# A fused two-layer tower: Q's and K's operands spread in the order in which their parts are finished

## The chip, the cores and the metric

One core of a Trainium2 chip runs the whole program. The metric is the time of one execution in microseconds of device time, the median of several runs.

## What is computed

The reference takes x of shape (2, 1024, 256, 4) through five stages, each but the first added to the running h of shape (2, 1024, 256):

```
h = tok(x)                              # depthwise causal convolution, read out
h = h + attention(layernorm(h))         # 16 heads of 64, rotary, causal softmax
h = h + experts(layernorm(h))           # top-1 of 8 experts
h = h + linear_attention(layernorm(h))  # over the heads
h = h + gated_linear(layernorm(h))      # two top-32 branches
```

Only the attention is touched. For each head, with q and k rotated:

```
scores  = q k^T / 8,  -inf above the diagonal
pattern = softmax(scores)
out     = sum over heads of (pattern v) W_O + b_O
```

## The kernel before, in words

**Pairs and steps.** The 16 heads are worked off as 8 pairs; a loop pass (`pair`) holds one pair `hp` for both batch rows b of 1024 tokens. The first and the last pass are written out, the six between run in a loop whose body holds two. Each pass has 24 steps, 12 for each batch row. On TensorE a step s computes the score tiles of step s + 2 (`scores`, L1712) and the product with V of step s - 2 (`times_V`, L1735); ScalarE takes exponents into P (L934) and casts them to PT_hi (L942); VectorE subtracts, PT_lo = P - PT_hi (`low`, L1271).

**Precision.** A 32-bit number is held as an fp16 high part plus an fp16 low part. q's high and low part are stacked on 128 partitions in Q2, and k's high part stands twice in K2, so that one matmul gives (q_hi + q_lo) k_hi. A second one, Kz times Qz, adds k_lo q_hi; a spare row of Qz holds the shift, the negative row maximum, against a row of ones in Kz. (Kz lies in the tile XN, whose name the profile shows.)

**Work beside the steps.** The table `BESIDE` (L420) gives every step a few further units by hand. `qk` m (m = 0 to 7) projects 512 tokens for the next pair: even m are Q, odd m are K, and m // 2 is the block of tokens, so m = 0 to 3 belong to the first batch row and 4 to 7 to the second. `max` is a tile of the maxima pass: TensorE computes scores from Q2 and K2 alone (`tile_scores`, L1690 to 1706), VectorE reduces them (`tile_max`, L1256) and at the end of 18 tiles takes the top scores (L1264). The next pair's 18 tiles of the first batch row begin at step 11 (("max", 1, 0) and ("max", 1, 1), at step 12 two more); those of the second begin at step 20. Side units go round over three PSUM banks, so a tile waits for the reduction of the one three units before.

**The rotation** (`rotate`, L725). ScalarE copies a block out of PSUM (L921), VectorE swaps partners (L1223), GpSimd multiplies by cosine and sine (L733, L736), VectorE adds (`rotated`, L1229), GpSimd casts to `hi` (L744, counter `qk_hi_ready`) and subtracts the low part into `lo_q` or `lo_k` (L748, counter `qk_lo_ready`, which starts at 1). So in each batch row Q's second block is finished before K's second block, and each block's high part before its low part.

**The spread** (`spread`, L574 to 588, SyncE's queue). For each batch row, twelve transfers of 128 KB, six per head, bring the parts from `hi`, `lo_q` and `lo_k` into the halves of Q2, K2, Qz and Kz of the other parity. All stand behind the wait for K's last high and low part, and all count on one counter per batch row:

```
sp.wait_ge(qk_hi_ready, NQK * hp + 4 * b + 4)
sp.wait_ge(qk_lo_ready, NQK * hp + 4 * b + 5)
```

`tile_scores` and `scores` on TensorE and, before it rotates the next pair, GpSimd (L760) wait until the counter says that all twelve have landed.

**SyncE's order in a pass** (L605 to 618): weights of the next pair (`load_proj`), the shift rows of the second batch row (L596), w_o (L613), the spread of the first batch row, that of the second, the shift rows of the next pair's first batch row. The queue works strictly in this order. Ahead of the first pass the prologue spreads both batch rows; there VectorE does the low parts and the sine (L1236 to 1250) and then 18 maxima in one go.

Of the kernel before, what the change touches and what calls it, by code (L numbers as in the profile page):

```python
# [18 lines left out]
B, T, D, DV, TAPS = 2, 1024, 256, 4, 4  # L19
# [47 lines left out]
def build(nc, ins, where, out):  # L67
    f32, f16, bf16 = mybir.dt.float32, mybir.dt.float16, mybir.dt.bfloat16
    ALU, ACT, AX = mybir.AluOpType, mybir.ActivationFunctionType, mybir.AxisListType
    ctx = ExitStack()  # L70
    with ctx:
        def sem(name):
            return ctx.enter_context(nc.semaphore(name))
# [45 lines left out]
        with ExitStack() as st:  # L119
            rope = sb("rope", [128, 2, T], stack=st)  # L120
            w_in = sb("w_in", [128, 2, KC, 128], stack=st)
            w_qk = sb("w_qk", [128, 2, KC, 128], stack=st)
            w_v = sb("w_v", [128, KC, 128], stack=st)
            w_qk16 = sb("w_qk16", [128, 2, 2, KC, 128], f16, st)
# [150 lines left out]
        biases_in = sem("biases_in")  # L275
        bq_scaled = sem("bq_scaled")
        wqk_permuted = sem("wqk_permuted")
        wqk_sorted = sem("wqk_sorted")
        wqk_hi_ready = sem("wqk_hi_ready")
        wv_hi_ready = sem("wv_hi_ready")  # L280
        wv_split = sem("wv_split")
        x16_hi_ready = sem("x16_hi_ready")
        qk_projected = sem("qk_projected")
# [9 lines left out]
        rest_zeroed = sem("rest_zeroed")  # L293
        ones_set = sem("ones_set")
        operands_stacked = [sem(f"operands_stacked{k}") for k in range(2)]
        tiles_scored = sem("tiles_scored")
        row_max_ready = sem("row_max_ready")
        top_score_ready = sem("top_score_ready")
# [228 lines left out]
        def alone(eng):  # L527

            eng.sem_inc(passed[eng.engine], 1)
# [4 lines left out]
        def _(sp):  # L534
# [38 lines left out]

            def spread(hp, par, b):  # L574

                sp.wait_ge(qk_hi_ready, NQK * hp + 4 * b + 4)
                alone(sp)
                sp.wait_ge(qk_lo_ready, NQK * hp + 4 * b + 5)
                alone(sp)
                tok = slice(b * T, (b + 1) * T)  # L580
                for h in range(2):
                    own, other = slice(64 * h, 64 * h + 64), slice(64 - 64 * h, 128 - 64 * h)
                    sp.dma_start(Q2[own, par, h, tok], hi[own, 0, tok]).then_inc(operands_stacked[b], 16)
                    sp.dma_start(Q2[other, par, h, tok], lo_q[own, tok]).then_inc(operands_stacked[b], 16)
                    sp.dma_start(K2[own, par, h, tok], hi[own, 1, tok]).then_inc(operands_stacked[b], 16)
                    sp.dma_start(K2[other, par, h, tok], hi[own, 1, tok]).then_inc(operands_stacked[b], 16)
                    sp.dma_start(Qz[own, par, h, tok], hi[own, 0, tok]).then_inc(operands_stacked[b], 16)
                    sp.dma_start(Kz[own, par, h, tok], lo_k[own, tok]).then_inc(operands_stacked[b], 16)

            def place_shift(hp, par, b):  # L590

# [90 lines left out]
        def _(pool):  # L682
# [19 lines left out]
            def permute(hp):  # L702

                pool.wait_ge(wqk_in, 64 * hp + 64)
                pool.wait_ge(qk_projected, NQK * hp + 1)
                alone(pool)
                for j, sc in enumerate((1.0 / SCALE, 1.0)):
                    src = w_in[:, j, :, :].rearrange("p c (h f q r) -> p (c h) f q r", h=2, f=2, q=2)
                    dst = w_qk[:, j, :, :].rearrange("p c (h q f r) -> p (c h) q f r", h=2, f=2, q=2)
                    for f in range(2):  # L710
                        last = nc.gpsimd.tensor_scalar(dst[:, :, :, f, :], src[:, :, f, :, :], sc, 0.0, ALU.mult, ALU.add)
                last.then_inc(wqk_sorted, 1)
                pool.wait_ge(wqk_sorted, hp + 1)
                alone(pool)
                nc.gpsimd.tensor_scalar(w_qk16[:, 0, :, :, :], w_qk[:], 1.0, 0.0, ALU.mult, ALU.add).then_inc(wqk_hi_ready, 1)
                pool.wait_ge(wqk_hi_ready, hp + 1)
                nc.gpsimd.tensor_tensor(w_qk16[:, 1, :, :, :], w_qk[:], w_qk16[:, 0, :, :, :], ALU.subtract).then_inc(wqk_permuted, 1)
                pool.wait_ge(wv_in, 32 * hp + 32)
                pool.wait_ge(v_projected, NV * hp + 1)
                alone(pool)  # L720
                nc.gpsimd.tensor_scalar(w_v16[:, 0, :, :], w_v[:], 1.0, 0.0, ALU.mult, ALU.add).then_inc(wv_hi_ready, 1)
                pool.wait_ge(wv_hi_ready, hp + 1)
                nc.gpsimd.tensor_tensor(w_v16[:, 1, :, :], w_v[:], w_v16[:, 0, :, :], ALU.subtract).then_inc(wv_split, 1)

            def rotate(hp, first=False):  # L725
# [30 lines left out]
            def pair(hp, par, first, last):  # L756
                if not last:
                    permute(hp + 1)
                    for b in range(2):
                        pool.wait_ge(operands_stacked[b], 192 * hp + 192)  # L760
                    rotate(hp + 1)

            over_pairs(pool, pair)
# [842 lines left out]
        def _(pe):  # L1606
# [83 lines left out]
            def tile_scores(hp, par, k, at):  # L1690
                b, h, u = k // 18, k // 9 % 2, k % 9
                if k % 18 == 0:
                    pe.wait_ge(operands_stacked[b], 192 * hp + 192)
                    if b == 1:
                        pe.wait_ge(operands_stacked[0], 192 * hp + 192)
                mine = CELLS[4 * u:4 * u + 4]
                for q in sorted({c[0] for c in mine}):
                    ks = [c[1] for c in mine if c[0] == q]
# [13 lines left out]
            def scores(hp, par, s):  # L1712
# [1 line left out]
                n, parts, _ = STEPS[s]  # L1714
                b, G, h = SUMS[n]
                if s in (0, 12):
                    pe.wait_ge(operands_stacked[b], 192 * hp + 192)
                    pe.wait_ge(shift_in[b], 32 * hp + 32)
                mine = units_of(s)
                for k, q, w, at in parts:  # L1720
# [369 lines left out]
```

## Time and profile before

| | us |
|---|---|
| median of 3 runs (lowest to highest) | 1471.81 (1470.79 to 1474.5) |
| the profiled execution | 1467.45 |
| its span in the trace | 1465.6 |
| busy: TensorE / VectorE / ScalarE / GpSimd | 1137.6 / 1018.4 / 694.4 / 560.8 |
| mean granted TensorE clock, share of 2.4 GHz | 0.883 |

Busy time is an average over stages: the attention's passes run from about 136 to 792 us of the span, the rest belongs to other stages. The span is that of one execution in the trace; the profiled execution's own time is 1.85 us more, and the median of the runs is 4.36 us above that. Seven passes spread operands for a next pair, so the same place comes seven times; the rows speak of it as the first to the seventh stall and pass. PE is TensorE, PEld its weight load, DVE VectorE, ACT ScalarE, POOL GpSimd, SPq SyncE's queue. In a timeline each row is start, duration, engine, line, operation, output <- input, count, and in brackets the idle time of the engine just before and what ended it. An operand's final digit is dropped in names: Q and K are Q2 and K2.

### The profile page before, as it was taken

The numbers are of one execution on the slowest core, as the hardware profiler recorded it, in microseconds if no ns is written. First come the engines' busy times: TensorE is split into PE (matmuls) and PEld (weight loads), VectorE is DVE, ScalarE is ACT, GpSimd is POOL, SyncE is SP. The second block draws the span as 40 slices with busy tenths as digits, with TensorE's granted clock in tenths as the row PEclk, the third lists the DMA queues.
The fourth block names the chain that finished last, engine by engine and source line by source line (L and its number), as shares of the span: only waits on it lengthen the run. The fifth ranks groups of instructions, "written<-read, shape, count | busy, mean of one in ns | idle before, by whom it ended". The sixth has DMA issues, their size and how long they took to land.

```text
span 1465.6 us, 34845 instructions
## 1 busy us (share of the span) xinstructions
PE 1137.6 (78%) x11474; PEld 807.0 (55%) x11475; DVE 1018.4 (69%) x2172; ACT 694.4 (47%) x1514; POOL 560.8 (38%) x597
## 2 busy tenths in 40 slices
PE   6775888888797888888897409999927999967766
PEld 5742565665555656565575207777715666643333
DVE  6788878778788878878876341111136888857997
ACT  2331656565666656666687603333313333343332
POOL 7242837648275673827500060000062333303331
PEclk9976999899998989999999759999968999975675
DMA  4514120312203022220300780111030000000000
GB/s 139 198 43 97 36 62 7 72 32 48 57 12 80 13 48 57 48 55 5 88 2 12 220 293 30 32 32 34 24 105 1 0 0 0 1 0 8 14 18 18
DMA packets 72010, 75.05 MB, mean 51 GB/s; under 512 B 34916, under 2 KB 53479, under 8 KB 71751
## 3 DMA queue, kind: packets, MB, share of 16 engines
q1 hardware_dynamic: 69240, 66.16, 16.5%
q0 software_dynamic: 2640, 7.21, 1.4%
q8 instruction: 75, 1.23, 0.4%
q14 instruction: 55, 0.45, 0.1%
HBM read 37.89 MB, written 10.22 MB: 33 GB/s over the span
## 4 chain that ended last, share of the span: by engine, by line
issue 28%; PE 25%; DVE 23%; POOL 6%; DVEq 5%; ACT 5%; SPq 5%; DMA 3%; POOLq 0%; ACTq 0%
DVE row_max L1256 6%; DVE PT_lo L1271 4%; PE banks L1666 4%; PE banks L1747 3%; PE banks L1950 2%; PE banks L1728 2%; PE banks L1701 2%; PE banks L1729 2%; PE banks L1763 2%; POOL sorted_x L767 2%; DVE Lr L1575 2%; DVE AT_lo L1482 2%; ACT AT_hi L1076 1%; DVE m L1571 1%; DMA XN<-lo_k 1%
## 5 line engine op out<-in xcount | busy, mean ns | idle before, releaser
L1271 DVE TENSOR_TENSOR PT_lo<-P,PT_hi 128x1024 f16<-128x1024 f32 (+1 forms) x192 | 221.5, 1155 | 8.3 <-ACT PT_hi L942 4.7
L1256 DVE TENSOR_REDUCE row_max<-banks 128x4 f32<-128x512 f32 x288 | 187.5, 681 | 52.1 <-PE banks L1701 37.3
L934 ACT ACTIVATE P<-banks 128x512 f32<-128x512 f32 (+1 forms) x320 | 165.0, 561 | 77.3 <-PE banks L1731 40.1
L1701 PE MATMUL banks<-K,Q 128*128 128x256 f16 (+3 forms) x480 | 124.2, 316 | 73.8 <-DMA XN<-lo_k 40.9
L942 ACT ACTIVATE PT_hi<-P 128x1024 f16<-128x1024 f32 (+1 forms) x192 | 161.8, 843 | 1.5 <-PE banks L1747 0.9
L1728 PE MATMUL banks<-Q,K 128*128 128x512 f16 (+3 forms) x384 | 133.7, 348 | 3.2 <-DMA Qz<-shift 3.2
L1747 PE MATMUL banks<-V_hi,PT_hi 128*128 128x65 f16 x1152 | 132.7, 200 | 1.3 <-DVE PT_lo L1271 1.2
L1747 PE MATMUL banks<-V_lo,PT_hi 128*128 128x64 f16 x1152 | 132.4, 198 | 0.0
L1747 PE MATMUL banks<-V_hi,PT_lo 128*128 128x65 f16 x1152 | 131.8, 198 | 0.0
L1729 PE MATMUL banks<-Qz,XN 128*128 128x512 f16 (+3 forms) x384 | 130.8, 348 | 0.0
L1666 PE MATMUL banks<-xnT,w_qk 128*128 128x512 f16 x384 | 102.4, 410 | 25.1 <-DVE row_max L1256 11.7
L1747 PEld LDWEIGHTS banks<-V_hi,PT_hi 128*128 128x128 f16 x1152 | 112.2, 102 | 13.4 <-issue 2.6
L733 POOL TENSOR_TENSOR q_cos<-qf,rope 128x512 f32<-128x512 f32 x64 | 90.0, 1408 | 70.8 <-ACT qf L921 70.8
L1747 PEld LDWEIGHTS banks<-V_lo,PT_hi 128*128 128x128 f16 x1152 | 111.2, 102 | 6.2 <-issue 1.9
L1747 PEld LDWEIGHTS banks<-V_hi,PT_lo 128*128 128x128 f16 x1152 | 110.9, 101 | 0.0
L806 POOL TENSOR_SCALAR qz<-qkT,cst 128x256 f32<-128x256 f32 x128 | 59.1, 483 | 126.1 <-DVE qkT L1466 126.1
L1701 PEld LDWEIGHTS banks<-K,Q 128*128 128x128 f16 x480 | 47.5, 102 | 106.7 <-DVE row_max L1256 33.7
L736 POOL TENSOR_TENSOR q_swap<-q_swap,rope 128x512 f32<-128x512 f32 x56 | 96.4, 1722 | 8.9 <-DVE q_swap L1223 8.9
L1879 PE MATMUL banks<-W,xnT 128*128 x368 | 85.5, 385 | 12.6 <-issue 12.6
L921 ACT ACTIVATE qf<-banks,b_in 128x512 f32<-128x512 f32 x64 | 44.0, 687 | 106.3 <-PE banks L1666 87.6
L744 POOL TENSOR_SCALAR hi<-q_rot 128x512 f16<-128x512 f32 x64 | 73.9, 1155 | 40.8 <-DVE q_rot L1229 40.8
L1879 PEld LDWEIGHTS banks<-W,xnT 128*128 128x128 f32 x368 | 68.0, 190 | 26.3 <-issue 18.0
(276 smaller groups left out, 3010.7 us busy)
## 6 DMA issues: line engine op xcount, KB each, us to landing
W<-in_L_ffn_W SPq DMA_DIRECT2D x16, 1024.0 KB, 12.0
x_in<-in_x SPq DMA_DIRECT2D x16, 512.0 KB, 4.1
K<-hi SPq DMA_DIRECT2D x64, 128.0 KB, 2.4
Q<-hi SPq DMA_DIRECT2D x32, 128.0 KB, 2.3
Q<-lo_q SPq DMA_DIRECT2D x32, 128.0 KB, 2.4
Qz<-hi SPq DMA_DIRECT2D x32, 128.0 KB, 2.3
XN<-lo_k SPq DMA_DIRECT2D x32, 128.0 KB, 2.4
sorted_x<-zeros POOLq DMA_DIRECT2D x23, 128.0 KB, 4.5
```

Source lines behind the costliest of these rows:

```text
L733: last = nc.gpsimd.tensor_tensor(q_cos[:, m % 2, :], qf[:, m % 2, :], rope[:, 0, t0:t0 + 512], ALU.mult)
L736: last = nc.gpsimd.tensor_tensor(q_swap[:, m % 2, :], q_swap[:, m % 2, :], rope[:, 1, t0:t0 + 512], ALU.mult)
L934: nc.scalar.activation(P[:, s % 3, a:e], bank(at)[:, 0:e - a], ACT.Exp).then_inc(probs_ready, 1)
L942: nc.scalar.activation(PT_hi[:, s % 3, 0:w], P[:, s % 3, 0:w], ACT.Copy).then_inc(PT_hi_ready, 1)
L1256: nc.vector.tensor_reduce(row_max[:, h, 4 * u:4 * u + 4], bank(at).rearrange("p (c t) -> p c t", c=4), AX.X, ALU.max).then_inc(row_max_rea ...
L1271: nc.vector.tensor_tensor(PT_lo[:, s % 3, 0:w], P[:, s % 3, 0:w], PT_hi[:, s % 3, 0:w], ALU.subtract).then_inc(PT_lo_ready, 1)
L1666: last = nc.tensor.matmul(bank(b), w_qk16[:, k, m % 2, c, :], x[:, c, m // 2 * 512:m // 2 * 512 + 512], start=(c == 0 and k == 0 and x is ...
L1701: last = nc.tensor.matmul(dst, Q2[:, par, h, b * T + q * 128:b * T + (q + 1) * 128], K2[:, par, h, b * T + ks[0] * 128:b * T + (ks[-1] + 1 ...
L1728: nc.tensor.matmul(dst, K2[:, par, h, keys], Q2[:, par, h, queries], start=True, stop=False)
L1729: last = nc.tensor.matmul(dst, Kz[:, par, h, keys], Qz[:, par, h, queries], start=False, stop=True)
L1747: last = nc.tensor.matmul(bank(4 + n % 2)[:, c:c + wide], X[:, s % 3, cols], V[:, par, 8 * b + k, h, 0:wide], start=first, stop=True, skip ...
L1879: nc.tensor.matmul(bank(6 + u)[:, 0:256], gelT[:, u, f, :], W2[:, bass.ds(e, 1), f, :].rearrange("p a f -> p (a f)"), start=(f == 0), stop ...
```

## The change

In `spread` the one pair of waits becomes four, each ahead of the transfers that need no more than it: Q's second high part, then Q2's own halves; Q's second low part, then Q2's other halves and Qz; K's second high part, then K2; K's second low part, then Kz. The four transfers of Qz and Kz count on a counter of their own, `operands_crossed`. The maxima pass waits for Q2's and K2's eight alone; the score steps and GpSimd wait for both counters. To make room, three counters of GpSimd's weight casts become one, `weights_cast`, with the same number of waits and increments.

```diff
--- before.py
+++ after.py
@@ -275,9 +275,7 @@
         biases_in = sem("biases_in")
         bq_scaled = sem("bq_scaled")
         wqk_permuted = sem("wqk_permuted")
-        wqk_sorted = sem("wqk_sorted")
-        wqk_hi_ready = sem("wqk_hi_ready")
-        wv_hi_ready = sem("wv_hi_ready")
+        weights_cast = sem("weights_cast")
         wv_split = sem("wv_split")
         x16_hi_ready = sem("x16_hi_ready")
         qk_projected = sem("qk_projected")
@@ -293,6 +291,7 @@
         rest_zeroed = sem("rest_zeroed")
         ones_set = sem("ones_set")
         operands_stacked = [sem(f"operands_stacked{k}") for k in range(2)]
+        operands_crossed = [sem(f"operands_crossed{k}") for k in range(2)]
         tiles_scored = sem("tiles_scored")
         row_max_ready = sem("row_max_ready")
         top_score_ready = sem("top_score_ready")
@@ -573,19 +572,26 @@
 
             def spread(hp, par, b):
 
+                tok = slice(b * T, (b + 1) * T)
+                own, other = [slice(0, 64), slice(64, 128)], [slice(64, 128), slice(0, 64)]
+                sp.wait_ge(qk_hi_ready, NQK * hp + 4 * b + 3)
+                alone(sp)
+                for h in range(2):
+                    sp.dma_start(Q2[own[h], par, h, tok], hi[own[h], 0, tok]).then_inc(operands_stacked[b], 16)
+                sp.wait_ge(qk_lo_ready, NQK * hp + 4 * b + 4)
+                alone(sp)
+                for h in range(2):
+                    sp.dma_start(Q2[other[h], par, h, tok], lo_q[own[h], tok]).then_inc(operands_stacked[b], 16)
+                    sp.dma_start(Qz[own[h], par, h, tok], hi[own[h], 0, tok]).then_inc(operands_crossed[b], 16)
                 sp.wait_ge(qk_hi_ready, NQK * hp + 4 * b + 4)
                 alone(sp)
+                for h in range(2):
+                    sp.dma_start(K2[own[h], par, h, tok], hi[own[h], 1, tok]).then_inc(operands_stacked[b], 16)
+                    sp.dma_start(K2[other[h], par, h, tok], hi[own[h], 1, tok]).then_inc(operands_stacked[b], 16)
                 sp.wait_ge(qk_lo_ready, NQK * hp + 4 * b + 5)
                 alone(sp)
-                tok = slice(b * T, (b + 1) * T)
                 for h in range(2):
-                    own, other = slice(64 * h, 64 * h + 64), slice(64 - 64 * h, 128 - 64 * h)
-                    sp.dma_start(Q2[own, par, h, tok], hi[own, 0, tok]).then_inc(operands_stacked[b], 16)
-                    sp.dma_start(Q2[other, par, h, tok], lo_q[own, tok]).then_inc(operands_stacked[b], 16)
-                    sp.dma_start(K2[own, par, h, tok], hi[own, 1, tok]).then_inc(operands_stacked[b], 16)
-                    sp.dma_start(K2[other, par, h, tok], hi[own, 1, tok]).then_inc(operands_stacked[b], 16)
-                    sp.dma_start(Qz[own, par, h, tok], hi[own, 0, tok]).then_inc(operands_stacked[b], 16)
-                    sp.dma_start(Kz[own, par, h, tok], lo_k[own, tok]).then_inc(operands_stacked[b], 16)
+                    sp.dma_start(Kz[own[h], par, h, tok], lo_k[own[h], tok]).then_inc(operands_crossed[b], 16)
 
             def place_shift(hp, par, b):
 
@@ -709,17 +715,17 @@
                     dst = w_qk[:, j, :, :].rearrange("p c (h q f r) -> p (c h) q f r", h=2, f=2, q=2)
                     for f in range(2):
                         last = nc.gpsimd.tensor_scalar(dst[:, :, :, f, :], src[:, :, f, :, :], sc, 0.0, ALU.mult, ALU.add)
-                last.then_inc(wqk_sorted, 1)
-                pool.wait_ge(wqk_sorted, hp + 1)
+                last.then_inc(weights_cast, 1)
+                pool.wait_ge(weights_cast, 3 * hp + 1)
                 alone(pool)
-                nc.gpsimd.tensor_scalar(w_qk16[:, 0, :, :, :], w_qk[:], 1.0, 0.0, ALU.mult, ALU.add).then_inc(wqk_hi_ready, 1)
-                pool.wait_ge(wqk_hi_ready, hp + 1)
+                nc.gpsimd.tensor_scalar(w_qk16[:, 0, :, :, :], w_qk[:], 1.0, 0.0, ALU.mult, ALU.add).then_inc(weights_cast, 1)
+                pool.wait_ge(weights_cast, 3 * hp + 2)
                 nc.gpsimd.tensor_tensor(w_qk16[:, 1, :, :, :], w_qk[:], w_qk16[:, 0, :, :, :], ALU.subtract).then_inc(wqk_permuted, 1)
                 pool.wait_ge(wv_in, 32 * hp + 32)
                 pool.wait_ge(v_projected, NV * hp + 1)
                 alone(pool)
-                nc.gpsimd.tensor_scalar(w_v16[:, 0, :, :], w_v[:], 1.0, 0.0, ALU.mult, ALU.add).then_inc(wv_hi_ready, 1)
-                pool.wait_ge(wv_hi_ready, hp + 1)
+                nc.gpsimd.tensor_scalar(w_v16[:, 0, :, :], w_v[:], 1.0, 0.0, ALU.mult, ALU.add).then_inc(weights_cast, 1)
+                pool.wait_ge(weights_cast, 3 * hp + 3)
                 nc.gpsimd.tensor_tensor(w_v16[:, 1, :, :], w_v[:], w_v16[:, 0, :, :], ALU.subtract).then_inc(wv_split, 1)
 
             def rotate(hp, first=False):
@@ -757,7 +763,8 @@
                 if not last:
                     permute(hp + 1)
                     for b in range(2):
-                        pool.wait_ge(operands_stacked[b], 192 * hp + 192)
+                        pool.wait_ge(operands_stacked[b], 128 * hp + 128)
+                        pool.wait_ge(operands_crossed[b], 64 * hp + 64)
                     rotate(hp + 1)
 
             over_pairs(pool, pair)
@@ -1690,9 +1697,9 @@
             def tile_scores(hp, par, k, at):
                 b, h, u = k // 18, k // 9 % 2, k % 9
                 if k % 18 == 0:
-                    pe.wait_ge(operands_stacked[b], 192 * hp + 192)
+                    pe.wait_ge(operands_stacked[b], 128 * hp + 128)
                     if b == 1:
-                        pe.wait_ge(operands_stacked[0], 192 * hp + 192)
+                        pe.wait_ge(operands_stacked[0], 128 * hp + 128)
                 mine = CELLS[4 * u:4 * u + 4]
                 for q in sorted({c[0] for c in mine}):
                     ks = [c[1] for c in mine if c[0] == q]
@@ -1714,7 +1721,8 @@
                 n, parts, _ = STEPS[s]
                 b, G, h = SUMS[n]
                 if s in (0, 12):
-                    pe.wait_ge(operands_stacked[b], 192 * hp + 192)
+                    pe.wait_ge(operands_stacked[b], 128 * hp + 128)
+                    pe.wait_ge(operands_crossed[b], 64 * hp + 64)
                     pe.wait_ge(shift_in[b], 32 * hp + 32)
                 mine = units_of(s)
                 for k, q, w, at in parts:
```

## Rows read from the trace of the kernel before

**Rows 1.** List of waits, whole run: who waited for whom; us, times, longest.
```profile
PE banks L1701 <- DMA XN<-lo_k: 40.9, 8, 15.1
```

**Rows 2.** Chain that ended last, fifth stall: start us, us, what.
```profile
523.55 0.54 SPq L583
...
531.85 2.36 DMA XN<-lo_k
```

**Rows 3.** Timeline of SyncE's queue, fifth stall: start us, us, instruction.
```profile
520.58 0.35 SPq L613 DMA_DIRECT2D w_o<-in_L_attn_W_O  x1
...
524.77 1.91 SPq L585 DMA_DIRECT2D K<-hi  x1
526.72 0.60 SPq L586 DMA_DIRECT2D K<-hi  x1
```

**Rows 4.** Timeline of TensorE, fifth and seventh stall; brackets: idle before it.
```profile
534.25 0.23 PE L1701 MATMUL banks<-K,Q 128*128 128x128 f16 x1 [4.01 <-DMA XN<-lo_k]
...
706.12 0.23 PE L1701 MATMUL banks<-K,Q 128*128 128x128 f16 x1 [2.70 <-DMA XN<-lo_k]
```

**Rows 5.** Timeline of VectorE, fifth stall.
```profile
534.80 1.29 DVE L1256 TENSOR_REDUCE row_max<-banks 128x4 f32<-128x512 f32 x2 [1.77 <-PE banks L1701]
536.00 0.55 DVE L1271 TENSOR_TENSOR PT_lo<-P,PT_hi 128x384 f16<-128x384 f32 x1
539.42 0.69 DVE L1256 TENSOR_REDUCE row_max<-banks 128x4 f32<-128x512 f32 x1 [2.87 <-PE banks L1701]
```

**Rows 6.** Timeline of GpSimd, fifth stall.
```profile
514.62 1.15 POOL L748 TENSOR_TENSOR lo_q<-q_rot,hi 128x512 f16<-128x512 f32 x1
...
521.30 0.92 POOL L744 TENSOR_SCALAR hi<-q_rot 128x512 f16<-128x512 f32 x1
522.30 1.16 POOL L748 TENSOR_TENSOR lo_k<-q_rot,hi 128x512 f16<-128x512 f32 x1
```

**Rows 7.** Seven stretches: us, busy us of PE, PEld, DVE, ACT, POOL; PEclk.
```profile
533.03:541.78 8.75, 7.53 (x85) 5.61 (x86) 4.11 (x8) 3.01 (x6) 6.20 (x6) 0.80 0.08 18
...
706.21:712.42 6.21, 6.14 (x87) 4.54 (x86) 5.06 (x8) 3.30 (x6) 6.13 (x6) 1.00 0.02 4
sum 58.82, PE 52.26 PEld 38.72 DVE 32.02 ACT 21.33 POOL 42.20; mean PE 7.47 PEld 5.53 DVE 4.57 ACT 3.05 POOL 6.03
```

**Rows 8.** Timeline of VectorE, seventh stall.
```profile
706.66 1.29 DVE L1256 TENSOR_REDUCE row_max<-banks 128x4 f32<-128x512 f32 x2 [0.45 <-PE banks L1701]
707.87 1.12 DVE L1271 TENSOR_TENSOR PT_lo<-P,PT_hi 128x384 f16<-128x384 f32 x1
709.67 0.69 DVE L1256 TENSOR_REDUCE row_max<-banks 128x4 f32<-128x512 f32 x1 [0.69 <-PE banks L1701]
...
711.02 1.47 DVE L1229 TENSOR_TENSOR q_rot<-q_swap,q_cos 128x512 f32<-128x512 f32 x1
712.42 0.68 DVE L1256 TENSOR_REDUCE row_max<-banks 128x4 f32<-128x512 f32 x1
```

**Rows 9.** Timeline of VectorE, sixth stall.
```profile
621.75 1.48 DVE L1271 TENSOR_TENSOR PT_lo<-P,PT_hi 128x384 f16<-128x384 f32 x1
```

**Rows 10.** Stretches behind the fifth and seventh stall (columns as above).
```profile
534.25:537.90 3.65, 3.65 (x40) 3.04 (x41) 1.75 (x3) 0.49 (x1) 3.23 (x3) 0.55 0.00 0
...
706.12:709.70 3.58, 3.58 (x49) 2.67 (x50) 2.44 (x5) 0.67 (x2) 3.50 (x4) 1.00 0.02 5
```

**Rows 11.** Timeline of VectorE, top scores of the fifth and seventh pass.
```profile
559.92 0.65 DVE L1264 TENSOR_REDUCE top_score<-row_max 128x2 f32<-128x2 f32 x8
...
730.57 0.65 DVE L1264 TENSOR_REDUCE top_score<-row_max 128x2 f32<-128x2 f32 x8
```

**Rows 12.** Timeline of VectorE, prologue.
```profile
120.57 0.69 DVE L1248 TENSOR_TENSOR lo_k<-q_rot,hi 128x512 f16<-128x512 f32 x1 [0.51 <-POOL hi L744]
121.18 10.85 DVE L1256 TENSOR_REDUCE row_max<-banks 128x4 f32<-128x512 f32 x18
```

**Rows 13.** List of waits, TensorE alone, 541 to 629 us.
```profile
PE banks L1666 <- issue: 3.3, 1, 3.3
```

## What I expect, and how it is worked out

> **What bounds the kernel now.** I read the list of waits first, then the chain that ended last, then the timelines of the five engines around one stall, and last the stretches side by side. The list of waits names what the change aims at: TensorE's score tiles of the maxima pass (L1701) wait for the transfer of K's low part, 8 times, 40.9 us in all, the longest 15.1 us [rows 1]. One of the eight is the prologue's; the other seven, 25.8 us in all, come one per loop pass, at step 11, where the next pair's maxima begin. All eight belong to the first batch row: that of the second is never waited for, so nothing can be won there.
>
> The fifth of the seven shows the pattern. The chain runs through SyncE's queue from 523.55 us to the twelfth transfer's issue at 531.85, which lands 2.36 us later [rows 2]. Eleven steps in 8.30 us, one of them stretched to 1.91 instead of 0.60 [rows 3], make 0.64 us per transfer. TensorE, idle for 4.01 us, starts at 534.25, so it was free at 530.24 [rows 4]. VectorE idles 1.77 us before the first two maxima and 2.87 us before the third; the rest of its work there is dense [rows 5]. So the bound at this place is the transfer, then TensorE behind it, and VectorE only from the fourth maximum on, at 541.78 [rows 7].
>
> **What the change moves.** All 24 transfers of a pair stay; their order, their waits and who counts them change.
>
> *SyncE, first batch row.* Before, the first transfer waited for K's low part, done at 523.46 [rows 6]. Now the six transfers of Q wait for Q's second half alone, whose low part was done at 515.77 [rows 6]. What holds them instead is the queue itself: in front of them stands the load of w_o, issued until 520.93 [rows 3]. From there: six transfers at 0.64 end at about 524.8; K's high part is ready at 522.22 [rows 6], so its four follow without a pause, and the tenth issue begins at 521.0 + 9 x 0.64 = 526.8, or 528.1 if one is stretched by 1.3 again. Landed: 529.1 to 530.5. TensorE comes at 530.24 and waits for 0 to 0.3 us in place of 4.01. VectorE wants the result only at 534.80 - 1.77 = 533.03 [rows 5], which covers more than that remainder. The two transfers of K's low part end at about 529.5 and are needed by the score steps of the next pair, at the end of the same loop pass, which takes (706.12 - 534.25) / 2 = 85.9 us [rows 4]: no cost.
>
> *What is late next.* With TensorE starting at 530.24, VectorE is the bound from 533.03 (call this point T) to the fourth maximum. Over the seven stretches from T to the fourth maximum the trace has 58.82 us, of which VectorE is busy for 32.02: the 26.80 us of idle time are the most that can go here [rows 7]. How dense can it be? The seventh stall is nearest to the changed kernel: TensorE's stall was short there (2.70 us) and VectorE idles for only 0.45 + 0.69 us [rows 4, 8]; its stretch of 6.21 us holds 5.06 of work, the fifth's of 8.75 holds 4.11 [rows 7]. The difference is the same instructions at other durations: the 384-column subtraction PT_lo takes 0.55 us in the fifth, 1.12 in the seventh [rows 5, 8] and 1.48 in the sixth [rows 9], and the addition q_rot 1.47 in the seventh [rows 8], while GpSimd works beside them. A denser VectorE meets GpSimd's rotation more often, so I take the seventh's 5.06 for all seven: 58.82 - 7 x 5.06 = 23.4 us. The bounds are 4.11 throughout (30.1 us) and, at the other end, the seventh's with the 1.48 of the sixth, 5.42 (20.9 us).
>
> The Trainium skill's GPSIMD Engine Reference (Specifications) speaks against a part of the gain: it says that GpSimd shares its SBUF interfaces with VectorE and contends with VectorE instructions that read two SBUF inputs, which both of these do. By that rule each of the seven would come at the longest durations and the sum would be the 20.9 us; the trace agrees that the durations stretch, yet the seventh, already nearly dense, shows 1.12 and not 1.48, so I keep 23.4.
>
> *TensorE's clock.* In the 3.65 us after the fifth stall the granted clock is 0.55 (mostly the lower level, 1.2 GHz), after the seventh it is 1.00 (2.4 GHz) [rows 10]. From the first to the third maximum TensorE lets pass 709.67 - 706.12 = 3.55 us at the upper level and 539.42 - 534.25 = 5.17 in the fifth [rows 4, 5, 8]. Started 2.79 us before T, the third is ready at T + 0.76 or T + 2.38; VectorE asks for it after two maxima (536.00 - 534.80 = 1.20 us [rows 5]) and the subtraction (0.55 to 1.12), at T + 1.75 to 2.3. At the upper level it costs nothing; I take that, since the stall ahead of it is gone.
>
> *Does the gain last?* From the fourth maximum to the reduction of the top scores the fifth pass needs 559.92 - 541.78 = 18.14 us, the seventh 730.57 - 712.42 = 18.15 [rows 11], although the seventh's TensorE came from a shorter stall and a higher clock. What follows is paced by VectorE alone and shifts as a whole. The second batch row's transfers also leave earlier and were never waited for.
>
> *Prologue.* The wait of 15.1 us there would shrink, but VectorE finishes the rotation's last subtraction at 121.26 and begins the 18 maxima at 121.18 without idle time [rows 12]. That work covers it: taken as 0. Without that cover at most 15.1 us would go, and my range doesn't use it.
>
> *Added waits.* Per pair SyncE gets four waits and four counter increments more, TensorE two waits, GpSimd two. Nothing shows their price alone; from GpSimd's end at 523.46 to the released issue at 523.55 is 0.09 us [rows 2, 6]. SyncE's are spent ahead of data that isn't ready. TensorE's come up to 16 times: 0 to 1.4 us, I take 0, as both operands landed long before. Behind SyncE's new waits stand the second batch row's transfers and then the shift rows, which wait for later steps anyway. GpSimd waits for the same transfers as before. Its three cast counters become one counter with the same number of waits: 0.
>
> **Sum.** The profiled execution took 1467.45 us (span 1465.6). 1467.45 - 23.4 = 1444.1. The median of the runs shown, 1471.81, is 4.4 us above the profiled one, so the forecast is 1471.8 - 23.4 = 1448.4 us, 1.6% less.
>
> **Rivals.**
> - *The clock stays low without the stall.* Then VectorE waits up to 0.6 us per pass for the third maximum: 4 us less gain, about 1452.5 us. For it: TensorE will wait for VectorE a little later. Against it: the 1.00 after the seventh stall.
> - *Only the order helps.* If the early waits passed no sooner than K's low part, ten transfers would be ahead instead of twelve: 1.28 us per pass, 9 us, 1462.8. Against it: Q's parts are done 7 us before.
> - *The time comes back as issue gaps.* TensorE has a gap of 3.3 us in the fifth pass that no engine or transfer ended [rows 13]. If it came by the clock on the wall and not by position in the program, it would grow by what is saved: half returned gives 1460, all of it 1472.
> - *Slower: the lower clock spreads.* TensorE, no longer late, waits for VectorE's maxima instead, and the clock may fall to the lower level in steps 13 to 18, where TensorE itself is dense. Each microsecond at that level costs half of one. It decides at 2 x 3.3 = 6.7 us more per pass at the lower level; at 10 us more, each pass loses 5.0 - 3.3 = 1.7 us, 12 us in all: 1484. For it speaks the 0.55 after a stall of 4 us; against it that the waits of the seventh pass were of this kind already and its 18.15 us were no longer than the fifth's.
>
> **How the numbers follow.** Forecast 0.70, clock low 0.10, order alone 0.05, gaps 0.09, slower 0.06. The range takes the bounds of the dense stretch: 30.1 us gain gives 1441.7; 20.9 less 4 for the clock, less 2 (7 x 0.3) for a late landing and 1.4 for added waits gives 13.5, 1458.3. I set 1441 to 1459, which leaves out the last three cases. A measurement of this kernel can tell about 0.3% (4.4 us) from no change: faster by more than that are the first three cases and half of the gaps, 0.89; within it the rest of the gaps, 0.05; slower 0.06.
>
> **What the new profile would show.** Right: TensorE's wait at L1701 for a transfer gone from the seven passes, a shorter one left in the prologue; in SyncE's queue six transfers of Q ahead of K's high part, starting right behind w_o; VectorE's idle time from T to the fourth maximum near 0, that stretch near 5 us; the clock near 1.00 there; T to the next T shorter by about 3.3 us. Wrong: a wait for K's high part of over 2.5 us, VectorE idle before the third maximum, or issue gaps that grew by as much as was saved.

## The result, and the profile after

The changed kernel takes 1422.35 us (median of 4 runs, 1421.02 to 1426.28) against 1471.57 beside it: ratio 0.9684, 95% interval [0.9662, 0.9706], 49.2 us less. The forecast was 23.4 us less, 1448.4, with a range from 1441 to 1459: the kernel got faster as forecast, the gain was twice as large, and the time lies below the range. The profiled execution of the changed kernel has a span of 1419.2 us (before 1465.6) and a mean granted clock of 0.893 (before 0.883). TensorE's and VectorE's lines of the code stand seven or eight further down: L1701 is L1708, L1256 is L1263, L1264 is L1271, L1271 is L1278.

SyncE's queue at the fifth stall (start, us, instruction), against [rows 3]:

```profile
489.86 0.35 SPq L619 DMA_DIRECT2D w_o<-in_L_attn_W_O  x1
490.58 1.17 SPq L580 DMA_DIRECT2D Q<-hi  x2
...
494.45 0.52 SPq L589 DMA_DIRECT2D K<-hi  x1
...
497.15 0.60 SPq L590 DMA_DIRECT2D K<-hi  x1
497.93 1.10 SPq L594 DMA_DIRECT2D XN<-lo_k  x2
```

The transfers of Q stand right behind w_o, as predicted, and the tenth issue comes 7.29 us after w_o's (forecast 6.2 to 7.5). It lands 2.3 us later, at 499.48, and TensorE starts at 499.53, 0.05 us after the end of its work before. VectorE follows densely, against [rows 4, 5]. Timelines of TensorE and of VectorE:

```profile
499.29 0.19 PE L1755 MATMUL banks<-V_hi,PT_lo 128*128 128x65 f16 x1
499.53 0.23 PE L1708 MATMUL banks<-K,Q 128*128 128x128 f16 x1
```

```profile
502.20 1.27 DVE L1263 TENSOR_REDUCE row_max<-banks 128x4 f32<-128x512 f32 x2
503.40 1.65 DVE L1278 TENSOR_TENSOR PT_lo<-P,PT_hi 128x384 f16<-128x384 f32 x1
...
506.21 1.11 DVE L1236 TENSOR_TENSOR q_rot<-q_swap,q_cos 128x512 f32<-128x512 f32 x1
507.25 0.68 DVE L1263 TENSOR_REDUCE row_max<-banks 128x4 f32<-128x512 f32 x1
```

From T, where VectorE wants the first maximum, to the fourth maximum, against [rows 7] (us, busy us of PE, PEld, DVE, ACT, POOL, then the granted clock):

```profile
502.20:507.25 5.05, 3.91 (x46) 2.40 (x44) 5.05 (x9) 3.41 (x6) 4.97 (x5) 1.00 0.02 5
...
sum 35.31, PE 28.37 PEld 17.78 DVE 35.31 ACT 23.74 POOL 34.73; mean PE 4.05 PEld 2.54 DVE 5.04 ACT 3.39 POOL 4.96
```

In all seven VectorE is busy for the whole stretch. The sum was forecast as 7 x 5.06 = 35.4 and is 35.31, so this term was 23.5 us and stood in the forecast as 23.4. From the first T to the seventh the kernel now takes (663.85 - 182.36) / 6 = 80.2 us per pass; before it was (706.21 - 184.12) / 6 = 87.0. That is 6.8 us less, where the prediction wanted about 3.3. So the missing half is in the same passes, outside these stretches.

To find it I cut the span at each reduction of top scores (VectorE's timeline, the rows L1264 and L1271 with x8). There are sixteen, two per pass, and the pieces between them belong in turn to one batch row's maxima:

| piece of the span, us | before | after | less |
|---|---|---|---|
| up to the first top scores | 132.12 | 130.46 | 1.7 |
| seven pieces with the first batch row's maxima | 305.6 | 276.4 | 29.2 |
| of these, T to the fourth maximum | 58.82 | 35.31 | 23.5 |
| of these, fourth maximum to top scores | 126.32 | 122.67 | 3.6 |
| eight pieces with the second batch row's maxima | 325.1 | 309.4 | 15.6 |
| the rest of the program | 702.86 | 702.92 | -0.1 |

The second batch row gave 15.6 us, where the prediction had "nothing can be won there". Each column is one profiled execution, and a single piece can differ by some 4 us with the clock: from the fourth maximum to the top scores, the second row takes 33.7 us in the third pass of before and 33.5 and 33.4 in the third and fifth of the changed kernel, each at a granted clock of 0.90, where the other passes but the last take 29.0 to 31.3 at 0.98 to 1.00.

### The profile page after: what moved, and what is told of

Its sections match the earlier page's. It is cut to its first block, busy times and chain, and to the rows that moved or that the text cites. A ratio compares the mean times of both kernels' runs of the same rounds, so it can differ in the third digit from the quotient of the medians.

```text
span 1419.2 us, 34920 instructions
## 1 busy us (share of the span) xinstructions
PE 1118.0 (79%) x11474; PEld 792.5 (56%) x11475; DVE 1021.2 (72%) x2172; ACT 692.2 (49%) x1514; POOL 563.7 (40%) x597
## 3 DMA queue, kind: packets, MB, share of 16 engines
q1 hardware_dynamic: 69240, 66.16, 17.2%
## 4 chain that ended last, share of the span: by engine, by line
issue 29%; DVE 26%; PE 24%; DVEq 6%; ACT 5%; SPq 4%; POOL 3%; DMA 3%; POOLq 0%; ACTq 0%
DVE row_max L1263 7%; DVE PT_lo L1278 5%; PE banks L1673 4%; PE banks L1958 2%; PE banks L1755 2%; PE banks L1736 2%; PE banks L1737 2%; PE banks L1771 2%; POOL sorted_x L774 2%; DVE Lr L1582 2%; PE banks L1708 2%; DVE AT_lo L1489 2%; ACT AT_hi L1083 1%; DVE q_rot L1236 1%; DVE m L1578 1%
## 5 line engine op out<-in xcount | busy, mean ns | idle before, releaser
L1278 DVE TENSOR_TENSOR PT_lo<-P,PT_hi 128x1024 f16<-128x1024 f32 (+1 forms) x192 | 228.7, 1193 | 8.3 <-ACT PT_hi L949 4.7
L1263 DVE TENSOR_REDUCE row_max<-banks 128x4 f32<-128x512 f32 x288 | 186.3, 678 | 22.1 <-PE banks L1711 14.8
L1708 PE MATMUL banks<-K,Q 128*128 128x256 f16 (+3 forms) x480 | 121.8, 308 | 47.7 <-DVE row_max L1263 31.3
L1736 PE MATMUL banks<-Q,K 128*128 128x512 f16 (+3 forms) x384 | 128.6, 335 | 3.2 <-DMA Qz<-shift 3.2
L1755 PE MATMUL banks<-V_hi,PT_hi 128*128 128x65 f16 x1152 | 125.8, 196 | 1.3 <-DVE PT_lo L1278 1.2
L1755 PE MATMUL banks<-V_lo,PT_hi 128*128 128x64 f16 x1152 | 125.8, 194 | 0.0
L1755 PE MATMUL banks<-V_hi,PT_lo 128*128 128x65 f16 x1152 | 125.4, 194 | 0.0
L1737 PE MATMUL banks<-Qz,XN 128*128 128x512 f16 (+3 forms) x384 | 125.2, 335 | 0.0
L1755 PEld LDWEIGHTS banks<-V_hi,PT_hi 128*128 128x128 f16 x1152 | 108.0, 98 | 10.9 <-DVE PT_lo L1278 1.9
L1755 PEld LDWEIGHTS banks<-V_lo,PT_hi 128*128 128x128 f16 x1152 | 106.9, 99 | 5.4 <-issue 1.1
L1755 PEld LDWEIGHTS banks<-V_hi,PT_lo 128*128 128x128 f16 x1152 | 107.0, 98 | 0.0
L1708 PEld LDWEIGHTS banks<-K,Q 128*128 128x128 f16 x480 | 46.7, 100 | 85.1 <-DVE row_max L1263 51.5
L750 POOL TENSOR_SCALAR hi<-q_rot 128x512 f16<-128x512 f32 x64 | 69.7, 1090 | 30.1 <-DVE q_rot L1236 30.1
```

Of the source, the lines that this page charges most:

```text
L1263: nc.vector.tensor_reduce(row_max[:, h, 4 * u:4 * u + 4], bank(at).rearrange("p (c t) -> p c t", c=4), AX.X, ALU.max).then_inc(row_max_rea ...
L1278: nc.vector.tensor_tensor(PT_lo[:, s % 3, 0:w], P[:, s % 3, 0:w], PT_hi[:, s % 3, 0:w], ALU.subtract).then_inc(PT_lo_ready, 1)
L1708: last = nc.tensor.matmul(dst, Q2[:, par, h, b * T + q * 128:b * T + (q + 1) * 128], K2[:, par, h, b * T + ks[0] * 128:b * T + (ks[-1] + 1 ...
L1736: nc.tensor.matmul(dst, K2[:, par, h, keys], Q2[:, par, h, queries], start=True, stop=False)
L1737: last = nc.tensor.matmul(dst, Kz[:, par, h, keys], Qz[:, par, h, queries], start=False, stop=True)
L1755: last = nc.tensor.matmul(bank(4 + n % 2)[:, c:c + wide], X[:, s % 3, cols], V[:, par, 8 * b + k, h, 0:wide], start=first, stop=True, skip ...
```

## What the second batch row had waited for

The second row's maxima begin at step 19 of the table (not at step 20, as said at the start). In the trace of before, TensorE's second-row maxima start behind gaps that carry the name "issue" or the name of VectorE's maximum, never that of a transfer. One of them, in the third pass, in TensorE's timeline and in SyncE's queue of the kernel before:

```profile
384.66 0.27 PE L1701 MATMUL banks<-K,Q 128*128 128x128 f16 x1 [3.02 <-issue]
```

```profile
382.26 0.60 SPq L588 DMA_DIRECT2D XN<-lo_k  x1
```

From the page's list of DMA issues of before (KB each, median us to landing):

```profile
XN<-lo_k SPq DMA_DIRECT2D x32, 128.0 KB, 2.4
```

The issue at 382.26 plus 2.4 us is 384.66, the moment at which TensorE starts. The same sum comes out in the second pass (295.85 + 2.4 = 298.25; start at 298.28), and in all seven passes TensorE starts 2.40 to 2.44 us after the row's last issue of K's low part. The seven gaps are 1.45, 1.83, 3.02, 1.84, 1.31, 2.15 and 1.70 us, 13.3 in all. The list of waits of before, TensorE alone from 130 to 790 us, had them under another name:

```profile
PE banks L1701 <- DMA XN<-lo_k: 25.7, 7, 4.6
PE banks L1701 <- DVE row_max L1256: 18.7, 29, 1.4
PE banks L1701 <- issue: 10.5, 5, 3.0
```

In the changed kernel the first tile of the same pass's second row starts without any gap, ahead of the first row's top scores (TensorE, then VectorE):

```profile
363.62 0.23 PE L1708 MATMUL banks<-K,Q 128*128 128x128 f16 x1
```

```profile
364.25 0.65 DVE L1271 TENSOR_REDUCE top_score<-row_max 128x2 f32<-128x2 f32 x8
```

What the gaps waited for is so far an inference from times that agree. The first two experiments test it.

## Experiments

**Each batch row alone.** The spread and the waits of one row are those of the changed kernel, those of the other those of before. For the first:

```diff
 def spread(...):
+    if b == 1:
+        sp.wait_ge(qk_hi_ready, NQK * hp + 4 * b + 4)
+        sp.wait_ge(qk_lo_ready, NQK * hp + 4 * b + 5)
+        ...
+        return
 def tile_scores(...):
         pe.wait_ge(operands_stacked[b], 128 * hp + 128)
+        if b == 1:
+            pe.wait_ge(operands_crossed[b], 64 * hp + 64)
```

The other has `b == 0` in both places. Expected of the first:

> Only the first batch row is spread in the new order and waits only for the eight transfers of Q2 and K2; the second row is spread as before, behind both old waits, and its maxima wait for all twelve. The prediction's reasoning: the second row was never waited for, so all that the change gives is here, and the time is that of the changed kernel, about 1422 us. Rival theory: the second row's twelfth transfer did hold TensorE up (gaps at L1701 of 1.3 to 3.0 us, 13.3 us in seven passes, which the trace of before puts down to issue or to VectorE), so those gaps stay, and grow by up to 1 us each since TensorE comes earlier; only the first row's 21 to 29 us go: 1443 to 1450 us, with gaps of 1.5 to 4 us ahead of the second row's first maximum in the trace.

Expected of the second:

> The mirror of the first: only the second batch row is spread in the new order with the narrower wait; the first row as before. The prediction's reasoning: nothing can be won there, 1469 to 1474 us. Rival theory: 12 to 18 us go, 1453 to 1460 us; the first row's waits for K's low part stay at 2.7 to 4 us each, and TensorE's gaps ahead of the second row's first maximum are gone.

| changed | median us | ratio to before, 95% | first-row pieces | second-row pieces |
|---|---|---|---|---|
| neither (before) | 1468.47 | | 305.6 | 325.1 |
| first row | 1445.76 | 0.9849 [0.9822, 0.9875] | 278.9 | 332.3 |
| second row | 1445.13 | 0.983 [0.9793, 0.9867] | 305.6 | 308.3 |
| both | 1422.35 | 0.9684 [0.9662, 0.9706] | 276.4 | 309.4 |

Each row gives 23 us; the two together are 46.0 of the 49.2. With the first row alone changed, the list of waits (TensorE, 130 to 790 us) calls the second row's gaps by their name (L1723 is the L1701 of before):

```profile
PE banks L1723 <- DMA XN<-lo_k: 15.4, 7, 3.0
```

The third of them, TensorE's timeline and the issue in SyncE's queue, 2.4 us ahead of it:

```profile
375.03 0.23 PE L1723 MATMUL banks<-K,Q 128*128 128x128 f16 x1 [3.03 <-DMA XN<-lo_k]
```

```profile
372.67 0.60 SPq L588 DMA_DIRECT2D XN<-lo_k  x1
```

All seven are second-row gaps; the first row has none left for K's low part. So the second batch row was waited for in every pass, and the prediction took the label for the cause. The gaps grew from 13.3 to 15.4 us, and the second-row pieces from 325.1 to 332.3: that the transfers do not come earlier by as much as TensorE explains the gaps' 2.1 us; 5.1 lie behind the row's first tile, where five of the seven passes start at a granted clock of 0.50 to 0.66 (before, four at 0.54 to 0.63), and were not taken apart further. With the second row alone changed, the list has the first row's seven waits as before:

```profile
PE banks L1723 <- DMA XN<-lo_k: 26.3, 7, 4.4
```

The run gained more than the 12 to 18 us that I expected: 23.3 us by the medians, 16.7 of them in the second-row pieces of the profiled executions. More than the 13.3 us of gaps came back; what a gap costs beyond its length is asked below.

**The order and the narrower wait apart.** One kernel has the new order and waits of the spread, but `tile_scores` waits for both counters; the other has the old order and waits, but `tile_scores` waits for `operands_stacked` alone.

```diff
 # new order, wait for all twelve
         pe.wait_ge(operands_stacked[b], 128 * hp + 128)
+        pe.wait_ge(operands_crossed[b], 64 * hp + 64)
```

> The new order and the new early waits of the spread, but the maxima pass waits for all twelve transfers of its row. If the order gives the gain (six transfers of Q are issued some 3.8 us earlier) and the narrower wait only the last two, 1.28 us per first-row stall, then TensorE waits 0.6 to 1.6 us per pass for K's low part, which VectorE's 1.77 us of slack cover in part: 1422 to 1430 us. If the narrower wait is needed, at least half of the gain is lost: over 1446 us.

> The old order and the old waits of the spread, but the maxima pass waits only for the eight transfers of Q2 and K2. In the old order the tenth of the twelve is the last of the eight, so the stall shrinks by two issues of 0.64 us: 1.28 us in each of seven first-row and up to as much in each of seven second-row stalls. Theory that the order carries the gain: 9 to 18 us less than before, 1453 to 1463 us. Theory that the narrower wait is what counts: under 1440 us.

The order alone takes 1426.02 us, ratio 0.9713 [0.9693, 0.9733]: nearly all of the gain. Its seven first-row waits for K's low part are 1.3 to 2.6 us long (expected 0.6 to 1.6), 13.1 us in all, and VectorE's slack covers most of that: it stands idle before the first maximum in two passes alone, 0.3 and 0.4 us. The narrower wait alone takes 1438.18 us, 0.9801 [0.9761, 0.9841]: 30 us less, where I expected 9 to 18. The first row's waits fell from 25.7 us to 18.3 and the second row's gaps from 13.3 to 5.8, and yet 7.4 us less waiting made the first-row pieces 14.0 us shorter (305.6 to 291.6). The work behind the stalls points to a reason. Two stretches of 3.65 us after its second and fifth stall (columns as above):

```profile
265.91:269.56 3.65, 3.65 (x41) 2.93 (x42) 1.89 (x3) 0.49 (x1) 3.57 (x4) 0.62 0.17 42
...
513.70:517.35 3.65, 3.65 (x49) 2.75 (x50) 2.96 (x5) 0.73 (x2) 3.57 (x3) 1.00 0.21 49
```

After five of its seven shorter stalls the granted clock is 1.00, against one of seven before. So I put TensorE's clock to the test by itself.

**TensorE kept busy in the stall.** The kernel before, with matmuls of 512 columns ahead of the wait, into the PSUM bank that the tile then overwrites. Transfers and waits stay as they were, so nothing becomes ready earlier; what can change is the state in which TensorE is when the transfer lands.

```diff
 def tile_scores(hp, par, k, at, warm=1):
     if k % 18 == 0:
+        for _ in range(warm * (12, 0)[b]):
+            nc.tensor.matmul(bank(at), x16_hi[:, 0, 0:128], x16_hi[:, 0, 0:512], start=True, stop=True)
         pe.wait_ge(operands_stacked[b], 192 * hp + 192)
```

The others have (12, 5), (0, 5) and (2, 0) in place of (12, 0).

> The kernel before, with 12 further matmuls of 512 columns (some 2.6 us of TensorE work whose result is overwritten) ahead of the first batch row's wait in every loop pass: TensorE is busy for most of the stall, the transfers and the waits are those of before, so only what TensorE's lower clock after a stall costs can go. Theory that the lower clock makes the row's maxima late and keeps VectorE waiting beyond the fourth maximum: 5 to 12 us less than before, with a granted clock near 1.00 in the 3.65 us after the stall. The prediction's reasoning (the clock costs VectorE nothing, VectorE alone paces): within 2 us of before. If the added matmuls end later than the transfers land: slower.

> As the run with 12 further matmuls, and 5 more (1.1 us) ahead of the second row's wait, whose gaps are 1.3 to 3.0 us. Theory that the lower clock costs there too: 1 to 4 us less than that run. If it costs nothing there: the same within 1 us.

> The kernel before, with 5 further matmuls of 512 columns (their result is overwritten) ahead of the second batch row's wait alone. The step from the run with 12 matmuls to the run with 12 and 5 was 1458.8 - 1445.2 = 13.7 us. Theory that TensorE's lower clock after the second row's gaps (0.54 to 0.63 in four of seven) costs by itself: 8 to 15 us less than before, 1455 to 1462 us, clock 1.00 in the 3.65 us after each second-row gap, the first row's still near 0.55. Rival: that step was noise or needs the first row's: under 4 us less, over 1466.

> Control: the kernel before with only 2 further matmuls (some 0.4 us) ahead of the first row's wait, so that 2 to 4 us of the stall stay idle. Theory that the gain of the 12 comes by the granted clock: the clock after the stalls stays near that of before in most passes, and the time is within 4 us of before. If added matmuls help in another way, by being there: 5 us or more less.

| matmuls added, first and second row | median us | ratio to before, 95% |
|---|---|---|
| 12, 0 | 1458.81 | 0.9927 [0.9899, 0.9955] |
| 0, 5 | 1460.15 | 0.9924 [0.9893, 0.9954] |
| 12, 5 | 1445.15 | 0.9825 [0.9799, 0.9851] |
| 2, 0 | 1465.42 | 0.9955 [0.9927, 0.9983] |

Twelve matmuls, five or both, whose result is thrown away, made the kernel 10 to 25 us faster. The effect of both rows together (25.4 us) is near the sum of the two alone (11.7 and 9.8). Twelve alone and five alone came out within what the theory of the lower clock had expected; twelve and five was more than I had expected for the second row (13.7 less than twelve alone, expected 1 to 4). The fifth stall of the kernel with twelve and none, TensorE's timeline, and the stretch behind it, against [rows 10]:

```profile
523.81 2.75 PE L1694 MATMUL banks<-xnT 128*128 128x512 f16 x12
526.80 0.23 PE L1703 MATMUL banks<-K,Q 128*128 128x128 f16 x1 [0.23 <-DMA XN<-lo_k]
```

```profile
526.80:530.45 3.65, 3.65 (x49) 2.74 (x50) 2.30 (x4) 0.74 (x2) 3.57 (x4) 1.00 0.02 4
```

The transfer still ends the stall, but TensorE comes out of it at the upper level (2.4 GHz). The clock's price can be read pass by pass: for the first row, the time from TensorE's first tile to the top scores, with the granted clock of the first 3.65 us (the fifth of before: 559.92 - 534.25 = 25.67):

| pass | before | 2 matmuls | 12 matmuls |
|---|---|---|---|
| 1 | 25.74 at 0.58 | 24.67 at 0.55 | 23.14 at 1.00 |
| 2 | 26.35 at 0.50 | 24.24 at 1.00 | 24.52 at 1.00 |
| 3 | 24.43 at 0.62 | 23.14 at 1.00 | 23.15 at 1.00 |
| 4 | 26.70 at 0.50 | 25.83 at 0.64 | 23.14 at 1.00 |
| 5 | 25.67 at 0.55 | 25.83 at 0.64 | 24.38 at 1.00 |
| 6 | 25.57 at 0.53 | 24.02 at 1.00 | 23.15 at 1.00 |
| 7 | 24.45 at 1.00 | 23.16 at 1.00 | 23.15 at 1.00 |

All values at 1.00 lie between 23.1 and 24.5, those that begin at the lower clock between 24.4 and 26.7. A pass without any added matmul that begins at 1.00 can be as short as one with twelve, so it is not the matmuls by themselves that shorten it. The sixth pass of the run with the second row alone changed, which keeps the old stall (3.27 us), from TensorE's first tile to the top scores:

```profile
610.00:633.15 23.15, 20.50 (x255) 14.76 (x256) 21.24 (x35) 15.88 (x35) 11.89 (x10) 1.00 0.30 69
```

Twelve matmuls did not lift the clock every time: with twelve and five the first pass still began at 0.57 and took 25.72 us. The control with two matmuls didn't come out as I had put it: three more passes than before started at 1.00 (four of seven; one of seven in each of the three traces with the old first-row stall: before, second row alone changed, none and five), and the run was 4.5 us faster. The three passes in which the clock rose are 1.3 to 2.1 us shorter, and those in which it stayed between 1.3 shorter and 0.2 longer. That fits the clock, but two matmuls are no clean control. Nor does the length of the idle time alone tell the clock: after 2.62 us of it the third pass of before began at 0.62, after 2.70 us the seventh at 1.00, and with two matmuls the third at 1.00 after 3.88 us.

How much of this did the prediction have? With 12 matmuls the seven stretches from T to the fourth maximum come to 46.8 us, 12.0 less than before, and those from there to the top scores to 122.6, 3.7 less. The 12.0 are part of VectorE's idle time of 26.80 us [rows 7], which the forecast had counted, so they are no addition to the 23.4; the 3.7 it had put at nothing.

In the second row, from its first tile to the next top scores, the seventh pass of before takes 31.09 us, beginning at a clock of 0.63:

```profile
731.69:762.78 31.09, 29.97 (x399) 23.20 (x399) 25.46 (x40) 23.66 (x51) 0.00 (x0) 0.95 0.01 2
731.69:735.34 3.65, 3.65 (x36) 2.80 (x37) 1.86 (x3) 1.66 (x4) 0.00 (x0) 0.63 0.02 4
```

The kernel with none and five takes 755.84 - 726.37 = 29.47 us for the same, 1.6 us less, and begins it at 1.00.

What of the stall is the wait itself? The kernel with the first row changed, and five matmuls in the second row's remaining stall:

> The run with the first row alone changed (1445.8 us), and 5 further matmuls ahead of the second row's wait, which keep TensorE busy in the stall that is left. The second row in new order is worth another 23.4 us (1445.8 - 1422.4). Theory that about half of this is the clock and half the wait: 1432 to 1438 us. If it were the wait alone: 1444 to 1447. If the clock alone: 1421 to 1426.

It took 1441.84 us, ratio 0.9802 [0.9764, 0.9839]: only 3.9 us less than without the five (5.4 if each is taken against the runs of before beside it), outside all three expected ranges. The second-row pieces fell from 332.3 to 325.7 us; the changed kernel's 309.4 are another 16.3 us below. So in these traces, once the first row is changed, the wait carries over two thirds of the second row's part and the clock the rest. With the first row as before the two are about equal: 325.1 us, 316.5 with none and five, 308.3 with the second row changed. The wait shows directly: TensorE's first tile came 0.9 to 2.4 us after the first row's top scores, 13.7 us over seven passes, and in the changed kernel it comes 0.63 us ahead of them in every pass, 4.4 us in all: 18.1 us, for the 16.3.

**Is anything left of the stall?** The changed kernel with the two transfers of Qz behind the four of K2:

```diff
     sp.dma_start(Q2[other[h], ...], lo_q[...])
-    sp.dma_start(Qz[own[h], ...], hi[own[h], 0, tok])
 ...
     sp.dma_start(K2[other[h], ...], hi[own[h], 1, tok])
+for h in range(2):
+    sp.dma_start(Qz[own[h], ...], hi[own[h], 0, tok])
 sp.wait_ge(qk_lo_ready, NQK * hp + 4 * b + 5)
```

> The changed kernel with the two transfers of Qz moved behind the four of K2, so that K2 is issued 1.2 us earlier. What is left of TensorE's wait for K's high part is 2.1 us in four passes, at most 0.6 each, and VectorE's slack covers it: within 2 us of the changed kernel, 1420 to 1424 us. If the stall were still bound by the transfers: 1.2 us per stall, 8 to 17 us less, 1405 to 1414.

1425.79 us, ratio 0.9693 [0.9666, 0.972]: the interval covers the changed kernel's 0.9684, and the median lies 1.8 us above the upper edge of what I expected, on the slower side. The changed kernel's remaining waits for K's high part, 2.1 us in four passes, are gone from all seven passes of this trace, and nothing was gained: K2's transfers no longer pace this place.

## Why the prediction had only half of the gain

**The term that was worked out held.** T to the fourth maximum: 35.31 us for 35.4 forecast, VectorE without a gap, clock 1.00. The order of the queue, the covered prologue (1.7 us up to the first top scores, of which 1.4 are there when SyncE issues the first weights, at 69.35 for 70.73 us, ahead of anything that the change touches; the kernel with 12 matmuls, whose prologue is that of before, has 130.07 us there), the added waits at nothing and K's low part without cost also came out. TensorE's remainder of 0 to 0.3 us was up to 0.6 in four passes, covered as said.

The Trainium skill's GPSIMD Engine Reference (Specifications) was weighed there as the reason for a smaller gain, since GpSimd contends with VectorE instructions of two SBUF inputs. The subtraction PT_lo beside GpSimd took 1.65 us in the fifth pass, even more than the 1.48 taken for that end, so the trace agrees that it stretches; but q_rot took 1.11 instead of 1.47 [rows 8], and the stretch as a whole came to 5.05. The measurement decides for the 23.4. That the stretch came out at 5.05 for 5.06 is in part luck: the one term was 0.53 us longer than taken [rows 8], the other 0.36 shorter.

**The step that failed: "All eight belong to the first batch row: that of the second is never waited for, so nothing can be won there."** I read it off one label in the list of waits. The second row waited in every pass, 13.3 us in all, under "issue" and under VectorE's maximum. Run alone, its part of the change gave 23.3 us by the medians, as much as the first row's. The rival of the issue gaps looked at those of L1666 alone [rows 13], which did not grow (two of about 3.2 us before and after); those at the maxima tiles, under the same label, were the waits that the change removes.

**The second step that failed: "What follows is paced by VectorE alone and shifts as a whole."** "At the upper level it costs nothing" held from T to the fourth maximum, of which it was said; but the prediction gave the clock of before no price behind the fourth maximum, where the changed kernel's trace is 3.6 us shorter, nor in the second row, where five matmuls alone took 8.6 us off the pieces. "Shifts as a whole" rested on two passes with equal stretches, 18.14 and 18.15 us [rows 11]. Both were disturbed in the same way. Fourth maximum to top scores, third and fifth pass of before:

```profile
365.00:382.22 17.22, 14.12 (x166) 9.80 (x164) 17.13 (x28) 13.02 (x30) 6.22 (x5) 1.00 0.30 70
541.78:559.92 18.14, 15.38 (x166) 10.40 (x164) 17.08 (x28) 13.38 (x30) 6.22 (x5) 0.91 0.37 86
```

The third pass takes 17.22 at a clock of 1.00, and the six others 18.04 to 18.29 at 0.91. In the fifth the granted clock is 0.50, the lower level, from 545 to 548 us:

```profile
541.78:545.00 3.22, 1.42 (x17) 0.72 (x15) 3.22 (x5) 1.24 (x3) 3.14 (x3) 0.98 0.01 3
545.00:548.00 3.00, 2.82 (x17) 1.44 (x18) 3.00 (x8) 2.18 (x7) 0.64 (x1) 0.50 0.00 0
```

In the changed kernel five of the seven take 17.2 us at 1.00 and two 18.29 at 0.91; the sum is 3.6 us less. For the changed fifth pass:

```profile
507.25:510.47 3.22, 1.11 (x12) 0.57 (x12) 3.22 (x5) 0.96 (x2) 3.22 (x2) 1.00 0.00 0
510.47:513.47 3.00, 2.82 (x37) 2.11 (x38) 3.00 (x8) 2.44 (x8) 2.19 (x3) 1.00 0.36 83
```

TensorE was busy there for even less of the 3.22 us (1.11 against 1.42), and the clock stayed up. Nor does the clock at the pass's start decide it: with two matmuls the first pass begins at 0.55 and takes 17.23 us behind the fourth maximum at 1.00, the sixth begins at 1.00 and takes 18.10 at 0.91. Why it falls in the one and not in the other, and why two dips stay, is open. The kernel with Qz last, which differs from the changed one in that order alone, has four such passes, so it is not shown that all of the 3.6 us come from the change.

**The sum as it stands.** Of the span's 46.4 us, 23.5 were forecast and found; 15.6 are the second batch row; 3.6 are the clock behind the fourth maximum; 1.7 come ahead of the first top scores, most of them ahead of anything that the change touches; 2.1 lie in the first-row pieces ahead of T and were not traced further. The rest of the 49.2 is the distance between the profiled executions and the medians.

The rival of a spreading low clock was wrong in its sign: TensorE waited more for VectorE afterwards (L1708 behind the maxima: 24.7 us; before 18.7, of which 2.8 were two of the second row's gaps under that name), and the mean clock rose from 0.883 to 0.893.

## What to carry to other kernels

A wait's label is the releaser that the records show; before a stall is called someone else's or nobody's, add the landing time of every transfer that the instruction waits for to its issue, at every place where the same wait stands. A stall of TensorE had two prices here, the wait and the clock at which TensorE came back: compare the same stretch at both clocks in the trace, over all passes and not over two. And a pass's two halves can be tested by putting the change into one of them.

## What the runs showed that I had not expected

Matmuls whose result nobody reads, put into a stall of 2.6 to 4.6 us, took 11.7 us off the kernel; in the table of passes the six at the lower clock average 25.7 us and the same six with 12 matmuls 23.6; five of them in stalls of 1.3 to 3.0 us took off 9.8. Even in the short gaps of the second row the clock had fallen to 0.54 to 0.63 four times in seven. The Trainium skill's TensorE: Matmul & The Clock Gate (HAM oscillation) tells of a kernel in which each tile waits for its transfer and starts again at the lower clock; the table of passes above shows the same, in six first-row passes of seven.
